# A linear-attention token loop: rows of the next tile transposed inside the gate/value product, query/key product first, rank sums in another PSUM bank

### Which function is being tuned?

```python
def attention(x, ...):                       # x = rmsnorm(layernorm(h))
    q = phi(apply_rope(heads(x @ Wq + bq)))  # phi(x) = elu(x) + 1
    k = phi(apply_rope(heads(x @ Wk + bk)))
    v = heads(x @ Wv + bv)
    g = heads(jax.nn.sigmoid(x @ Wg + bg))
    def step(carry, inp):                    # over chunks of 64 tokens
        S, Z = carry
        S = S + einsum('bhtd,bhte->bhde', kc, vc)
        Z = Z + kc.sum(axis=2)
        num = einsum('bhtd,bhde->bhte', qc, S)
        den = einsum('bhtd,bhd->bht', qc, Z)[..., None] + 1e-06
        return ((S, Z), gc * (num / den))
    ...
    return out @ Wo + bo
# router: probs = softmax(xf @ router_W + router_b); top 2 of 8 experts;
# each expert takes its first CAPACITY tokens, so a token's rank in its expert is needed
```

### Which lines change?

The transposed rows get two buffers (xaT_hi and xaT_lo are indexed by the tile's parity). The transposes of xa for tile `i-1` are done in step `i`, between the two halves of tile `i-2`'s gate/value product, where before the transposes of tile `i-2` stood near the start of step `i`. The splits on ScalarE and DVE move with them to the later part of the step. On TensorE the query/key product comes ahead of the router's logits, with the kv product of chunk 1 between its halves; the xr transposes come ahead of the embedding product; and the rank sums are written to the bank p_tr instead of p_tok, so their waits are for other readers.

```diff
--- before.py
+++ after.py
@@ -194,8 +194,8 @@
         ssq1, ssq2 = sb("ssq1", [P, 2]), sb("ssq2", [P, 2])
         junk = sb("junk", [P, D])
         xa = sb("xa", [P, 2, D])
-        xaT_hi = sb("xaT_hi", [P, DH, P], F32R)
-        xaT_lo = sb("xaT_lo", [P, DH, P], F32R)
+        xaT_hi = sb("xaT_hi", [P, 2, DH, P], F32R)
+        xaT_lo = sb("xaT_lo", [P, 2, DH, P], F32R)
         ra, rb_, rp, mn = (sb(n, [P, 2 * D]) for n in ("ra", "rb2", "rp", "mn"))
         ex = sb("ex", [P, 2 * D])
         ph = sb("ph", [P, 2, 2 * D])
@@ -386,16 +386,10 @@
                 a, b, c, d, e = i, i - 2, i - 3, i - 4, i - 5
                 if has(c):
                     kv(c, (u - 3) % 4, 0)
-                if has(b):
-                    pe.wait_ge(S["xa"], b + 1)
-                    wait(pe, S["xaT_lo"], b)
-                    wait(pe, S["xrT"], b - 3)
-                    for k in range(DH):
-                        mm = pe.transpose(p_xt[:, k * P:(k + 1) * P], xa[:, (u - 2) % 2, k * P:(k + 1) * P], ident)
-                    mm.then_inc(S["xaT"], 1)
                 if has(d):
                     pe.wait_ge(S["att"], d + 1)
                     wait(pe, S["atT_lo"], d)
+                    wait(pe, S["rread"], ranked_until(i - 2))
                     for k in range(DH):
                         mm = pe.transpose(p_tr[:, k * P:(k + 1) * P], att[:, u % 2, k * P:(k + 1) * P], ident)
                     mm.then_inc(S["atT"], 1)
@@ -405,9 +399,43 @@
                     for k in range(DH):
                         mm = pe.transpose(p_num[:, k * P:(k + 1) * P], ph[:, cp, k * P:(k + 1) * P], ident)
                     mm.then_inc(S["tq"], 1)
-                    kv(c, (u - 3) % 4, 1)
+                if a == 2:
+                    pe.wait_ge(su_dve, BIASED)
+                    pe.wait_ge(w_low, 2 * DH + DH)
+
+                def project(q, bank, done, between=None):
+                    c0 = q * 2 * D
+                    pe.matmul(bank[:], ones_r[:], bias_hl[:, c0:c0 + 2 * D], start=True, stop=False)
+                    bp = b % 2
+                    halves = [(xaT_hi[:, bp, k, :], xaT_lo[:, bp, k, :], w_hi[:, k, c0:c0 + 2 * D], w_lo[:, k, c0:c0 + 2 * D]) for k in range(DH)]
+                    split_product(pe, bank[:], halves[0:1], first=False, last=False)
+                    if between is not None:
+                        between()
+                    split_product(pe, bank[:], halves[1:2], first=False).then_inc(S[done], 1)
+
+                def next_rows():
+
+                    n = a - 1
+                    if has(n):
+                        pe.wait_ge(S["xa"], n + 1)
+                        wait(pe, S["xaT_lo"], n)
+                        wait(pe, S["xrT"], n - 3)
+                        for k in range(DH):
+                            mm = pe.transpose(p_xt[:, k * P:(k + 1) * P], xa[:, n % 2, k * P:(k + 1) * P], ident)
+                        mm.then_inc(S["xaT"], 1)
+
+                def second_half():
+
+                    if has(c):
+                        kv(c, (u - 3) % 4, 1)
+                if has(b):
+                    pe.wait_ge(S["xaT_lo"], b + 1)
+                    pe.wait_ge(S["xaT_hi"], b + 1)
+                    wait(pe, S["rope_read"], b)
+                    project(0, p_qk, "qk", second_half)
+                else:
+                    second_half()
                 if pair_at(a) is not None:
-                    wait(pe, S["rread"], ranked_until(a - 1))
                     pe.wait_ge(S["xrT"], e)
                     wait(pe, S["norm1"], min(a, NT))
                     wait(pe, S["lcopy"], pair_at(a))
@@ -416,21 +444,6 @@
                             mm = pe.matmul(p_tok[:, D + v * N_EXP:D + (v + 1) * N_EXP], xrT[:, v, k, :], w_r[:, k, :],
                                            start=k == 0, stop=k == DH - 1)
                     mm.then_inc(S["logit"], 1)
-                if a == 2:
-                    pe.wait_ge(su_dve, BIASED)
-                    pe.wait_ge(w_low, 2 * DH + DH)
-
-                def project(q, bank, done):
-                    c0 = q * 2 * D
-                    pe.matmul(bank[:], ones_r[:], bias_hl[:, c0:c0 + 2 * D], start=True, stop=False)
-                    split_product(pe, bank[:], [(xaT_hi[:, k, :], xaT_lo[:, k, :], w_hi[:, k, c0:c0 + 2 * D],
-                                                 w_lo[:, k, c0:c0 + 2 * D]) for k in range(DH)],
-                                  first=False).then_inc(S[done], 1)
-                if has(b):
-                    pe.wait_ge(S["xaT_lo"], b + 1)
-                    pe.wait_ge(S["xaT_hi"], b + 1)
-                    wait(pe, S["rope_read"], b)
-                    project(0, p_qk, "qk")
                 if has(c):
                     pe.wait_ge(S["qT"], c + 1)
                     pe.wait_ge(S["bd"], 2 * c + 2)
@@ -440,12 +453,6 @@
                                            qT[:, h, CHUNK * ch:CHUNK * ch + CHUNK], bd[:, ch, h, :], start=True, stop=True,
                                            skip_group_check=True)
                     mm.then_inc(S["num"], 1)
-                if has(a):
-                    pe.wait_ge(feat_in[u % 2], (a - u % 2) * 8 + 16)
-                    wait(pe, S["norm1"], a)
-                    wait(pe, S["lcopy"], pairs_until(a))
-                    wait(pe, S["rread"], ranked_until(a - 1))
-                    pe.matmul(p_tok[:, 0:D], feat[:, u % 2, :], mtab[:], start=True, stop=True).then_inc(S["tok"], 1)
                 if has(e):
                     pe.wait_ge(S["xr"], e + 1)
                     wait(pe, S["xaT_lo"], min(e + 4, NT))
@@ -453,9 +460,16 @@
                     for k in range(DH):
                         mm = pe.transpose(p_xt[:, k * P:(k + 1) * P], xr[:, e % XR, k * P:(k + 1) * P], ident)
                     mm.then_inc(S["xrT_ps"], 1)
+                if has(a):
+                    pe.wait_ge(feat_in[u % 2], (a - u % 2) * 8 + 16)
+                    wait(pe, S["norm1"], a)
+                    wait(pe, S["lcopy"], pairs_until(a))
+                    pe.matmul(p_tok[:, 0:D], feat[:, u % 2, :], mtab[:], start=True, stop=True).then_inc(S["tok"], 1)
                 if has(b):
                     wait(pe, S["vth"], b)
-                    project(1, p_vg, "vg")
+                    project(1, p_vg, "vg", next_rows)
+                else:
+                    next_rows()
                 if has(d):
                     pe.wait_ge(S["atT_lo"], d + 1)
                     wait(pe, S["x1"], d)
@@ -466,12 +480,11 @@
                     bt = batch_at(i, PICKED)
                     n = ROUTED[bt][1]
                     pe.wait_ge(S["picked"], bt + 1)
-                    wait(pe, S["norm1"], min(a + 1, NT))
-                    wait(pe, S["lcopy"], pairs_until(a))
-                    o, end = D + 2 * N_EXP, D + 2 * N_EXP + (n + 1) * N_EXP
-                    pe.matmul(p_tok[:, o:end], tri_b[:], picked[:, 0:n + 1, :].rearrange("p a b -> p (a b)"), start=True, stop=True, skip_group_check=True)
+                    wait(pe, S["atT_lo"], min(max(d + 1, 0), NT))
+                    o, end = D, D + (n + 1) * N_EXP
+                    pe.matmul(p_tr[:, o:end], tri_b[:], picked[:, 0:n + 1, :].rearrange("p a b -> p (a b)"), start=True, stop=True, skip_group_check=True)
                     for v in range(1, n + 1):
-                        mm = pe.matmul(p_tok[:, o + v * N_EXP:end], ones_b[:], picked[:, 0:n + 1 - v, :].rearrange("p a b -> p (a b)"),
+                        mm = pe.matmul(p_tr[:, o + v * N_EXP:end], ones_b[:], picked[:, 0:n + 1 - v, :].rearrange("p a b -> p (a b)"),
                                        start=False, stop=True, skip_group_check=True)
                     mm.then_inc(S["rank_ps"], 1)
 
@@ -500,11 +513,6 @@
 
             def step(i, u):
                 a, a1, b, c, d, e = i, i - 1, i - 2, i - 3, i - 4, i - 5
-                if has(b):
-                    pp = (u - 2) % 2
-                    act.wait_ge(S["xaT"], b + 1)
-                    wait(act, S["vg"], b)
-                    act.copy(xaT_hi[:].rearrange("p k n -> p (k n)"), p_xt[:, 0:D]).then_inc(S["xaT_hi"], 1)
                 if has(d):
                     act.wait_ge(S["atT"], d + 1)
                     wait(act, S["wo"], d)
@@ -550,6 +558,11 @@
                     act.wait_ge(S["mn"], b + 1)
                     wait(act, S["ph"], b)
                     act.activation(ex[:], mn[:], ACT.Exp, scale=-1.0).then_inc(S["ex"], 1)
+                if has(a1):
+                    act.wait_ge(S["xaT"], a1 + 1)
+                    wait(act, S["vg"], a1 - 1)
+                    act.copy(xaT_hi[:, a1 % 2].rearrange("p k n -> p (k n)"), p_xt[:, 0:D]).then_inc(S["xaT_hi"], 1)
+                if has(b):
                     act.wait_ge(S["vg"], b + 1)
                     wait(act, S["kv"], 2 * (b - 1))
                     wait(act, S["att"], b - 1)
@@ -708,10 +721,6 @@
 
                 if has(c):
                     masked_state(0)
-                if has(b):
```

(13 more changed lines are left out.)

### Where does the old version spend its time?

How to read it: one execution, slowest core, us unless ns; L and a number is a source line. 1 busy time by engine, 2 the same in 40 slices (tenths; PEclk the granted TensorE clock), 3 DMA queues, 4 the chain that set the end, 5 groups by cost and what they waited for, 6 DMA issues and landing times. The chain is left out here.

```text
span 2880.4 us, 43733 instructions
## 1 busy us (share of the span) xinstructions
PE 2567.3 (89%) x14846; PEld 2034.4 (71%) x14846; DVE 2023.7 (70%) x3575; ACT 1208.2 (42%) x2386; POOL 1507.8 (52%) x1627
## 2 busy tenths in 40 slices
PE   2998888988849999993699999999997599999999
PEld 1666666666649999993466666666664289999999
DVE  4676666666646656653699999999985577777775
ACT  1565555554423333331334334343332155555554
POOL 2556666666632222211567766766753135555556
PEclk9998888888869999997799999999999599999999
DMA  6300000001022232211222322323323744443441
GB/s 164 107 5 18 25 23 20 13 14 41 12 62 79 72 106 72 84 39 57 84 100 103 110 101 103 112 98 103 106 81 104 251 160 133 141 138 132 132 137 55
DMA packets 169600, 251.70 MB, mean 87 GB/s; under 512 B 34149, under 2 KB 83971, under 8 KB 168747
## 3 DMA queue, kind: packets, MB, share of 16 engines
q1 hardware_dynamic: 153578, 213.45, 22.5%
q0 software_dynamic: 15488, 35.49, 4.2%
q10 hardware_dynamic: 320, 0.03, 0.0%
HBM read 142.12 MB, written 115.38 MB: 89 GB/s over the span
## 5 line engine op out<-in xcount | busy, mean ns | idle before, releaser
L1301 PE MATMUL disp_a<-disp_w,disp_xn 128*128 128x512 f32 x1024 | 460.1, 592 | 3.8 <-POOL disp_w L1385 3.8
L1781 POOL TENSOR_TENSOR comb_c_lo<-comb_cc,comb_c_hi 128x512 fp32r<-128x512 f32 x256 | 330.5, 1294 | 252.5 <-ACT comb_c_hi L1758 240.4
L1347 ACT ACTIVATE disp_w<-disp_w 128x1024 f32<-128x1024 f32 x128 | 135.7, 1061 | 491.0 <-DVE disp_w L1453 491.0
L1301 PEld LDWEIGHTS disp_a<-disp_w,disp_xn 128*128 128x128 f32 x1024 | 193.8, 189 | 200.6 <-issue 184.6
L1734 PE MATMUL comb_y<-all_hi,comb_c_hi 128*128 128x256 f32 x1024 | 298.1, 291 | 4.2 <-POOL comb_c_lo L1781 4.2
L1734 PE MATMUL comb_y<-all_hi,comb_c_lo 128*128 128x256 f32 x1024 | 290.4, 284 | 0.0
L1734 PE MATMUL comb_y<-all_lo,comb_c_hi 128*128 128x256 f32 x1024 | 290.2, 283 | 0.0
L1380 POOL TENSOR_TENSOR disp_halves<-disp_w 128x512 f32<-128x512 f32 x128 | 165.4, 1292 | 236.0 <-ACT disp_w L1347 123.2
L1770 ACT ACTIVATE comb_e<-comb_l 128x512 f32<-128x512 f32 x256 | 153.0, 598 | 266.0 <-PE comb_l L1718 265.4
L132 PE MATMUL disp_l<-all_hi,disp_xT_hi 128*128 128x512 f32 x512 | 244.2, 477 | 2.9 <-ACT disp_lb L1349 2.9
L1385 POOL TENSOR_TENSOR disp_w<-disp_w,disp_ru 128x1024 f32<-128x1024 f32 x128 | 244.8, 1913 | 0.0
(11 more groups left out here) (286 smaller groups left out, 7251.5 us busy)
## 6 DMA issues: line engine op xcount, KB each, us to landing
scratch_logits<-disp_lb SPq DMA_DIRECT2D x128, 512.0 KB, 2.7
comb_lt<-scratch_logits SPq DMA_DIRECT2D x64, 1024.0 KB, 5.2
first_raw<-L_attn_W SPq DMA_DIRECT2D x16, 1024.0 KB, 7.4
sexp_ew<-L_ffn_expert_w SPq DMA_DIRECT2D x64, 256.0 KB, 3.7
scratch_dispatched<-att_zero SPq DMA_DIRECT2D x10, 1024.0 KB
moe_xrow<-scratch_dispatched SPq DMA_DIRECT2D x40, 256.0 KB, 4.6
scratch_expert_rows<-moe_y POOLq DMA_DIRECT2D x40, 256.0 KB, 2.9
out<-all_res SPq DMA_DIRECT2D x16, 512.0 KB, 6.8
```

Of the source, the lines that this page charges most:

```text
L1301: mm = pe.matmul(p_a[bank % 3][:], xn[:, g % 2, 2 * m + a, h * (P + 1):h * (P + 1) + P], w[:, k % RING, a * QS:(a + 1) * QS], start=m == 0 ...
L1781: pool.tensor_tensor(c_lo[:, k % WEIGHTS, :], cc[:, k % WEIGHTS, :], c_hi[:, k % WEIGHTS, :].bitcast(F32), ALU.subtract).then_inc(S["clo"], 1)
```

### How fast was the old version?

| | |
|---|---|
| time, median of 3 runs | 2874.78 us (2873.65 to 2882.76) |
| the profiled execution | 2882.05 us, span 2880.4 us |
| TensorE (PE) busy in the span | 2567.3 us, 89% |
| VectorE (DVE) busy | 2023.7 us, 70% |
| ScalarE (ACT) busy | 1208.2 us, 42% |
| GpSimd (POOL) busy | 1507.8 us, 52% |
| granted TensorE clock, mean | 0.928 of full speed |

### What was expected?

The attention token loop was taken as a ring through TensorE, DVE and ScalarE, with a GpSimd floor of 10.5 us per tile. Terms -32 - 13 + 8 = -37 us from 2875 gave 2838 us, range 2808 to 2872.

### Faster or slower?

New time over old: 0.9876, so faster.

The changed kernel takes 2840.29 us (median of 4 runs, 2837.21 to 2845.55) against 2875.06 us before: ratio 0.9876, 95% interval 0.9853 to 0.9899, so 34.8 us less. The profiled execution took 2837.21 us. First its page: the span, TensorE's row of part 1 and the granted clock in 40 slices.

What follows compares the result with a forecast made beforehand.

Steps and rivals of the forecast that it cites:

- transposes -32: Attention token loop: row transposes and the wait for their halves leave the query/key product's path, 0.5 us per tile, 32 us saved.
- rank sums -13: TensorE's rank products no longer wait for the layer norm's ScalarE step: 27 us over ten batches, 13 us left.
- later routing +8: Router's logits come behind the query/key product, so DVE's routing work delays the rotation in some odd steps: 8 us net cost.
- the wait for ph behind it: TensorE's wait for ph after the rank products was to take back about half of their 27 us.
- GpSimd's ring: GpSimd's in-order work in the token loop, 7.7 us per tile, plus about 3 us waiting for ScalarE's two norm steps.
- A floor near 10.5 us per tile: Estimated least time per tile in the token loop, from GpSimd's in-order work and its waits for ScalarE.
- the strongest counter-case: TensorE's wait for xa inside the gate/value product closes a longer ring, 0.3 us per tile, 19 us slower: 2894 us.

### Why the time came out as predicted, and which steps did not

**The main cause.** The change saves 34.8 us (2875.06 to 2840.29 us) because it takes away most of the time that TensorE ran at half its clock in the attention loop: the granted clock from 300 to 600 us went from 0.83 to 0.99 and 0.95. In these 300 us TensorE is idle for longer than before, 47.7 us against 37.6, and busy for 252.3 against 262.4. With the time that one tile takes, 11.40 us before and 10.65 after (from one numerator to the next, mean of 32 tiles), that is an estimated 9.97 us of busy time per tile before and 8.96 after, and 1.43 and 1.69 us of idle time. So the gain is in the busy time, where the same matmuls run faster, and not in the sum of the waits. Two parts of the change bring it. One is the move of the rank sums, which ends the wait ahead of them: with it alone the kernel took 2849.3 us, 28.2 us less. The other is the transposes and their splits ahead of the query/key product: the prefetch, added to the moved rank sums in the old order, took 15.0 us more off (2834.3 us). The new order on TensorE brought no gain beside them. Each of the two parts raised the clock: to 0.91 and 0.90 in the two windows with the rank sums moved alone, to 0.92 and 0.94 with all but the rank sums. No run holds the clock fixed, so this division of the gain is read from the traces.

**The size.** 2838 us was predicted and 2840.3 measured, so the direction and the total were right; that they agree to 2 us is in part luck. The total was a sum of three terms (transposes -32, rank sums -13, later routing +8), and their sizes depend on what else has been done. With the transposes and the order in place and the rank sums put back the kernel took 2853.6 us: 23.9 us for the first two parts (forecast 24) and 13.3 us for the rank sums on top (forecast 13). The other way round the rank sums give 28.2 us and the rest 9.0 us, which is not clear of noise, as the intervals of the two ratios overlap. The terms fit one order of adding and not the other: in the other order the rank sums' term was 15 us too small and the transposes' term 17 us too large, and the two errors cancel.

**The rank sums, reason incomplete.** The term counted the 16.0 us of idle time in six batches, made 27 us of it for ten, and took off half for the wait for ph behind it. Over the whole loop this wait is 21.2 us in eight batches. The half was right: with the rank sums moved alone, TensorE's wait for ph from 300 to 600 us grew by 8.0 us, where 12.5 us of waiting had gone. By idle time alone the term would be some 11 us, and 28.2 were measured. What it left out is the clock, which the prediction had put with the transposes. Before the change TensorE is idle for 3.14 us ahead of the rank sums at 397.74 us, and the clock stands at 0.50 from 397.5 to 413.6 us, although TensorE is busy for 15.00 of those 16.10 us. One batch's stretch from numerator to numerator took 17.7 us, where its neighbours took 8.5 to 12.4; over five such waits these stretches took 15.9 to 17.7 us, and the clock in the 16.1 us behind them was 0.50 to 0.79. The rank sums waited only because their bank was also that of the layer norm's input, which ScalarE reads at the end of the step. The Trainium skill, page "PSUM — Partial Sum Buffer", section "PSUM bank collisions raise a hardware error", says that accesses of different engines must be kept apart by bank and not by address; that rule is why a neighbour's columns in the bank cost a wait. The trace agrees with the dependency: the rank sums start at 397.74 us, right behind the layer norm's end at 397.63. What a collision would do, no run here shows.

**The transposes, mechanism right in part, size half.** The forecast put 0.5 us per tile, 32 us, on the transposes and the wait for the splits leaving the stretch ahead of the query/key product. Added to the moved rank sums it was 15.0 us, and with them TensorE's idle time did not fall (36.3 us of 300 with the rank sums moved alone, 47.7 with the whole change): the wait for the splits went, and one for xa came. In the new order, which has nothing between the transposes and the query/key product to cover the splits, the prefetch is needed: with it alone undone the kernel took 2896.0 us, 55.7 us more than the changed kernel and more than the kernel before. A tile took 11.77 us against 10.65, with TensorE waiting 0.8 us for xaT_lo in each on average, and the clock was back at 0.89 and 0.83.

**Why the parts do not add: GpSimd's ring.** GpSimd runs its own in-order program of each step, and parts of it wait for ScalarE, which in turn waits for GpSimd. A floor near 10.5 us per tile was predicted from this ring. Measured per tile: 11.40 us before (11.8 had been read from the number of recorded transposes), 10.81 with the rank sums alone, 11.02 with the rest alone, 10.65 with all. GpSimd in one tile of the changed kernel, in order of time:

```profile
461.33 0.23 POOL L598 TENSOR_SCALAR att_ve<-att_mv 128x1 f32<-128x1 f32 x1
...
463.27 0.74 POOL L638 TENSOR_TENSOR att_n1g<-att_n,att_gain 128x256 f32<-128x256 f32 x1 [0.68 <-ACT att_n L575]
...
468.61 0.75 POOL L593 TENSOR_TENSOR att_rr<-att_ssq,att_half 128x1 f32<-128x1 f32 x1 [1.26 <-ACT att_junk L542]
469.54 1.08 POOL L626 DMA_INDIRECT scratch_dispatched<-att_xr,att_srow  x1 [0.18 <-issue]
470.93 0.97 POOL L626 DMA_INDIRECT scratch_dispatched<-att_xr,att_srow  x1 [0.30 <-issue]
471.97 0.23 POOL L598 TENSOR_SCALAR att_ve<-att_mv 128x1 f32<-128x1 f32 x1
```

From one start of the embedding norm (461.33) to the next (471.97) is 10.6 us. GpSimd works through it in order, and its only waits are for ScalarE, 0.68 us ahead of n1g and 1.26 us ahead of the power, and it is idle for 0.18 and 0.30 us ahead of the two scatters. From 300 to 750 us it waits so for ScalarE in each of 39 steps (49.1 and 28.3 us), and for DVE in three (4.2 us). With one scatter of the two left out, the changed kernel fell by 59.6 us to 2780.7 us, at a clock of 1.00 from 300 to 600 us, and the kernel before by 34.8 us only; the change is worth 63.6 us there. About 29 us (63.6 - 34.8) of what the change could give are thus held back by the scatters, and their share of that ring is the likely way; they were left out together with their DMA traffic, which was not tried by itself.

**The wait inside the gate/value product, the strongest counter-case.** It came: 42.5 us from 300 to 750 us, in 33 tiles, ahead of the transposes. It did not make the kernel slower (2894 us had been named for that). xa comes at the end of the part of GpSimd's ring that holds the norm and the power, so the wait is where TensorE now meets that ring: with half of the scatters left out it shrank from 1.39 to 0.75 us each time. For the most part the clock did not fall for it: it is 0.99 from 300 to 450 us, where such waits of up to 2.1 us stand in most steps. But once it did. Behind such a wait of 2.07 us, at 588.80 us, the changed kernel has its longest stretch at half clock between 100 and 750 us:

```profile
575.00:590.00 15.00, 11.53 (x61) 7.92 (x61) 9.52 (x26) 8.50 (x24) 10.80 (x16) 1.00 0.05 16
590.00:606.90 16.90, 16.90 (x60) 12.90 (x59) 8.43 (x22) 7.21 (x20) 9.30 (x17) 0.50 0.04 14
```

The interval between numerators there is 16.8 us, as long as those of the rank sums were. So the new wait has its cost too, through the clock of the stretch behind it.

**The router's logits behind the query/key product.** 8 us of cost had been set for it. With the old order back the kernel took 2834.3 us, 6.0 us less than the changed kernel, which fits, but the intervals of the two ratios overlap, so the sign is not settled.

### What carries over to other kernels?

Price a wait of TensorE by its idle time and by the clock of the stretch behind it: a wait of 3 us that came about once in eight tiles, caused by a neighbour in the same PSUM bank, cost here 28.2 us when it was taken away alone, and the rest of the change gave 23.9 us alone. Terms of a sum that end at the same floor do not add; find the engine whose in-order ring comes next (here GpSimd at 10.6 us per tile) before adding them, and look for the next gain in that ring. A product that is put first needs its operands made a step ahead: without the prefetch the same order was slower than the old one.

### What did the runs show of the hardware?

After an idle stretch of 3.14 us TensorE's granted clock was 0.50 for 16.1 us, though TensorE was busy for 15.00 us of them by the record. In the changed kernel it was 0.50 from 590.0 to 606.9 us behind a wait of 2.07 us, and there TensorE was busy for all of the 16.90 us. The same kind of wait does not always do it: in the 16.1 us behind three other waits of 3.1 to 3.2 us the mean clock was 0.79, 0.58 and 0.79, and from 300 to 450 us of the changed kernel, with waits of up to 2.1 us in most steps, it was 0.99. In the kernel before, a 128x512 matmul of the query/key product took 0.63 us at 405.25 us, at a clock of 0.50, and 0.40 us at 417.11 us, at 0.99. The transposes of 128x128 took 314 ns each before, at a mean clock of 0.83, and 294 ns after, at 0.99 and 0.95. An indirect scatter of 128 rows held GpSimd for 1051 ns before and 1048 ns after, whatever the rest of the loop did.
